# Feed-forward stage of a gated block rebuilt: tokens transposed one slot ahead, rows kept in place

### What does this kernel compute?

```python
xn = _layernorm(x, axis=-1)                       # x: 4 x 1024 tokens of 256
s = _L0_attn_ref(xn, w_qkv, w_out)                # causal attention, 16 heads of 16
for i in range(6):                                # the feed-forward stage, on xn
    h = gelu(xn @ W1[i].T + B1[i])                # 256 -> 1024
    xn = h @ W2[i].T + B2[i] + xn                 # 1024 -> 256
    if i < 5:
        xn = _layernorm(xn, LN_G[i], LN_B[i])
out = x + s * silu(xn)
```

### Which lines change?

`project` loses three copies per group (high parts, low parts and rows kept for the next stage), norms straight into `xres`, and splits the weights of the first feed-forward block as it goes. `mlp` holds transposed tokens for two slots instead of all, transposes every slot's rows one slot ahead from `xres`, has one output accumulator in PSUM instead of two, moves part of the norm to GpSimd, and spreads the first searches for row maxima over the last six slots instead of two, in PSUM banks of their own. The output rows stay in SBUF for `combine`; before they went to DRAM and came back. All loops of both stages are unrolled.

```diff
 def project(...):
-            keep_low(0, 0)          # DMA gtl -> xtl, one per group
...
+            for g in range(GROUPS):
+                if g + 2 < GROUPS:
+                    sp.wait_ge(normed, g + 1)
+                    load_x(g + 2)
+                    sp.wait_ge(piece_split, g + 1)
+                    weight_piece(sp, keep, w1t, w2t, 0, g + 2, piece_loaded)
+                for m in range(4):
+                    sp.wait_ge(part2_done, 4 * g + m + 1)
+                    rows = (qd if m < 2 else kd)[P * (m % 2):P * (m % 2) + P]
+                    sp.dma_start(rows[:, :, GT * g:GT * (g + 1)], part[m][:]).then_inc(part_stored[m], 16)
...
+                split_rest(g, 2)
+                split_rest(g, 3)
+                dve.wait_ge(piece_loaded[g % 2], 32 * (g // 2 + 1))
+                split_piece(nc, dve, keep, 0, g, piece_high, g + 1).then_inc(piece_split, 1)
...
-                    keep_high(g + 1, 1 - u)
-                    keep_rows(g + 1, 1 - u)
+def weight_piece(sp, keep, w1t, w2t, i, g, loaded):
+    w1v = w1t.rearrange("i (c p) h -> i p c h", p=P)
+    sp.dma_start(keep["raw1"][g % 2][:], w1v[i][:, :, P * g:P * (g + 1)]).then_inc(loaded[g % 2], 16)
+    sp.dma_start(keep["raw2"][g % 2][:], w2t[i, P * g:P * (g + 1), :]).then_inc(loaded[g % 2], 16)
+def split_piece(nc, dve, keep, par, g, high, high_count):
+    nc.vector.tensor_copy(w1h[:, :, cols], raw1[:])
+    nc.vector.tensor_copy(w2h[:, g, :], raw2[:]).then_inc(high, 1)
+    dve.wait_ge(high, high_count)
+    nc.vector.tensor_tensor(w1l[:, :, cols], raw1[:], w1h[:, :, cols].bitcast(F32), ALU.subtract)
+    return nc.vector.tensor_tensor(w2l[:, g, :], raw2[:], w2h[:, g, :].bitcast(F32), ALU.subtract)
 def mlp(...):
-        y_ps = [b.ps(f"m_y_ps{u}", [P, TILES, DIM]) for u in range(2)]
+        y_ps = b.ps("m_y_ps", [P, TILES, DIM])
+        s_ps = [b.ps(f"m_s_ps{k}", [P, BANK]) for k in range(2)]
...
+            def up(n):
...
+                tile = 6 * (k - 2)
+                for c in range(HALVES):
+                    for w, x in ((w1h, xth), (w1h, xtl), (w1l, xth)):
+                        m = nc.tensor.matmul(h_ps[n % 2][:], w[i % 2][:, c, k * P:(k + 1) * P], x[t % 2][:, c, :], ...)
+                        if t + 1 < SLOTS and 0 <= tile < HALVES * TILES:
+                            turn_tile(t + 1, tile)
+                        tile += 1
...
+            for tile in range(HALVES * TILES):
+                turn_tile(0, tile)
+            for n in range(CHUNKS + 2):
+                if n < CHUNKS:
+                    up(n)
+                for p in AT.get(n, ()):
+                    piece(p)
+                if n >= 2:
+                    down(n - 2)
 def combine(...):
-   nc.scalar.activation(gate[s][:], keep["f"][:, bass.ds(i, 1), :].squeeze(1), ACT.Silu)
+   nc.scalar.activation(gate[s][:], keep["xres"][:, bass.ds(i, 1), :].squeeze(1), ACT.Silu)
```

More of the change, by code:

```diff
@@ L129, in row_max, with project @@
     return nc.vector.reduce_max(mx[:, half, first:first + heads, qt], scores, AX_X)
-def project(nc, x, wqkv, scratch, keep):
+def weight_piece(sp, keep, w1t, w2t, i, g, loaded):
[3 more added lines that the diff above has]
+def split_piece(nc, dve, keep, par, g, high, high_count):
+    cols = slice(P * g, P * (g + 1))
+    w1h, w1l, w2h, w2l = (keep[n][par] for n in ("w1h", "w1l", "w2h", "w2l"))
+    raw1, raw2 = keep["raw1"][g % 2], keep["raw2"][g % 2]
+    nc.vector.tensor_copy(w1h[:, :, cols], raw1[:])
[3 more added lines that the diff above has]
+    return nc.vector.tensor_tensor(w2l[:, g, :], raw2[:], w2h[:, g, :].bitcast(F32), ALU.subtract)
+def project(nc, x, wqkv, w1t, w2t, scratch, keep):
     qd, kd, vd = scratch["q"], scratch["k"], scratch["v"]
-    xth, xtl, xres, y, ident = keep["xth"], keep["xtl"], keep["xres"], keep["y"], keep["ident"]
+    xres, ident = keep["xres"], keep["ident"]
     with ExitStack() as ctx:
@@ L139, in project @@
         w_raw = b.sb("p_w_raw", [P, HALVES, 3 * DIM])
-        wh, wl = (keep["shared"][n][:, 0:HALVES * 3 * DIM].rearrange("p (c n) -> p c n", c=HALVES) for n in range(2))
+        wh = b.sb("p_wh", [P, HALVES, 3 * DIM], F32R)
+        wl = b.sb("p_wl", [P, HALVES, 3 * DIM], F32R)
         gth = [b.sb(f"p_gth{u}", [P, HALVES, GT], F32R) for u in range(2)]
@@ L193, in store @@
[L193 to L199, removed]
-            keep_low(0, 0)
[L202 to L221, removed]
+            load_x(1)
+            for g in range(2):
+                weight_piece(sp, keep, w1t, w2t, 0, g, piece_loaded)
+            for g in range(GROUPS):
[8 more added lines that the diff above has]
+                    sp.dma_start(rows[:, :, GT * g:GT * (g + 1)], part[m][:]).then_inc(part_stored[m], 16)
+                sp.wait_ge(v_copied, g + 1)
+                sp.dma_start(vd.rearrange("(g j p) d -> g p j d", p=P, j=TILES)[g], vout[g % 2][:]).then_inc(v_stored[g % 2], 16)
@@ L243, in _, with inverse, statistics @@
             pool.wait_ge(half_ready, 3)
-            pool.sem_inc(part2_done, 4)
-            def inverse(g, u):
+            def inverse(g):
                 pool.wait_ge(var_ready, g + 1)
[L248 to L265, removed]
+                nc.gpsimd.tensor_tensor(rstd[g % 2][:], var[g % 2][:], keep["mhalf"][:], ALU.pow).then_inc(rstd_ready, 1)
+            inverse(0)
+            inverse(1)
+            for g in range(GROUPS):
+                for m in range(4):
+                    pool.wait_ge(part1_done, 4 * g + m + 1)
+                    if g:
+                        pool.wait_ge(part_stored[m], 16 * g)
+                    nc.gpsimd.tensor_tensor(part[m][:, 2, :], rest[m][:], part[m][:, 1, :], ALU.subtract).then_inc(part2_done, 1)
+                    if m == 1 and g + 2 < GROUPS:
+                        inverse(g + 2)
         @block.vector
         def _(dve):
[L270 to L276, removed]
+            def statistics(g):
+                u = g % 2
+                dve.wait_ge(x_loaded[u], 16 * (g // 2 + 1))
                 for j in range(TILES):
@@ L310, in _ @@
+            norm(0)
             dve.wait_ge(w_loaded, 16)
             nc.vector.tensor_copy(wh[:], w_raw[:]).then_inc(w_high, 1)
-            low(0, 0, 1)
+            low(0)
             dve.wait_ge(w_high, 1)
             nc.vector.tensor_tensor(wl[:], w_raw[:], wh[:].bitcast(F32), ALU.subtract).then_inc(w_split, 1)
[L315 to L330, removed]
@@ L332, in _ @@
-            pairs(dve, body)
+            statistics(1)
+            for g in range(GROUPS):
+                if g + 1 < GROUPS:
+                    norm(g + 1)
+                split_rest(g, 0)
+                split_rest(g, 1)
+                if g + 2 < GROUPS:
+                    statistics(g + 2)
+                if g + 1 < GROUPS:
+                    low(g + 1)
+                split_rest(g, 2)
+                split_rest(g, 3)
+                dve.wait_ge(piece_loaded[g % 2], 32 * (g // 2 + 1))
+                split_piece(nc, dve, keep, 0, g, piece_high, g + 1).then_inc(piece_split, 1)
@@ L351, in keep_high, with high @@
[L351 to L357, removed]
+            def high(g):
+                act.wait_ge(transposed, g + 1)
+                if g >= 2:
+                    act.wait_ge(v_done, g - 1)
+                nc.scalar.activation(gth[g % 2][:], tr_ps[:], ACT.Copy).then_inc(high_done, 1)
@@ L365, in part1 @@
             def part1(g, m):
-                act.wait_ge(rest_done, 4 * g + m + 5)
+                act.wait_ge(rest_done, 4 * g + m + 1)
                 nc.scalar.activation(part[m][:, 1, :], rest[m][:], ACT.Copy).then_inc(part1_done, 1)
[L369 to L384, removed]
-                        keep_high(g + 1, 1 - u)
-                    part1(g, 2)
-                    part1(g, 3)
-                    if not (last and u == 1):
-                        keep_rows(g + 1, 1 - u)
-                    act.wait_ge(v_done, g + 3)
-                    act.wait_ge(v_stored[u], 16 * p + 16)
-                    nc.scalar.activation(vout[u][:], v_ps[:], ACT.Copy).then_inc(v_copied, 1)
@@ L394, in _ @@
-            pairs(act, body)
+            high(0)
+            for g in range(GROUPS):
+                part0(g, 0)
+                part0(g, 1)
+                part1(g, 0)
+                if g + 1 < GROUPS:
+                    high(g + 1)
+                part1(g, 1)
+                part0(g, 2)
+                part0(g, 3)
+                part1(g, 2)
+                part1(g, 3)
+                act.wait_ge(v_done, g + 1)
+                if g >= 2:
+                    act.wait_ge(v_stored[g % 2], 16 * (g // 2))
+                nc.scalar.activation(vout[g % 2][:], v_ps[:], ACT.Copy).then_inc(v_copied, 1)
@@ L408, in transpose @@
                 i.then_inc(transposed, 1)
-            transpose(0, 0)
+            transpose(0)
             pe.wait_ge(w_split, 1)
-            def body(p, last):
-                for u in range(2):
-                    g = 2 * p + u
-                    pe.wait_ge(low_done, g + 2)
```

(295 more changed lines are left out.)

297 lines of the change are left out of this document (46 added, 251 removed).

### Where does the old version spend its time?

One profiled execution on the slowest core, in us unless ns is written; L12 is line 12 of the kernel. 1 busy time (PEld: TensorE's weight loads), 2 busy tenths in 40 slices (PEclk: granted clock), 3 DMA queues, 4 the chain that ended last, 5 costly groups with the idle time before them and its releaser, 6 DMA issues. The chain is left out here.

```text
span 1806.1 us, 33624 instructions
## 1 busy us (share of the span) xinstructions
PE 1716.2 (95%) x11664; PEld 1312.9 (73%) x11664; DVE 1149.1 (64%) x2325; ACT 958.0 (53%) x1364; POOL 323.2 (18%) x317
## 2 busy tenths in 40 slices
PE   6979999999999999999999999997999989999947
PEld 5869999999999989999999998875444433444236
DVE  7846666666666656666666643366877866877326
ACT  5834555555555545555555554432666665666723
POOL 3511111111111111111111111110121211121214
PEclk9989999999999999999999999998999998999969
DMA  6940000000000000000000050003474754574113
GB/s 206 306 140 13 12 17 16 13 12 17 13 9 12 17 16 12 13 17 12 16 12 12 0 83 24 23 24 64 76 112 75 109 84 73 88 107 73 48 57 137
DMA packets 104427, 97.97 MB, mean 54 GB/s; under 512 B 26636, under 2 KB 88588, under 8 KB 104316
## 3 DMA queue, kind: packets, MB, share of 16 engines
q1 hardware_dynamic: 104256, 96.39, 23.9%
q10 hardware_dynamic: 60, 0.10, 0.0%
HBM read 62.15 MB, written 29.62 MB: 51 GB/s over the span
## 5 line engine op out<-in xcount | busy, mean ns | idle before, releaser
L626 ACT ACTIVATE m_hid<-m_h_ps,m_b1s 128x512 f32<-128x512 f32 x384 | 264.3, 688 | 571.0 <-PE m_h_ps L752 558.9
L687 DVE TENSOR_TENSOR m_hidl<-m_hid,m_hidh 128x512 fp32r<-128x512 f32 x384 | 307.4, 809 | 323.9 <-ACT m_hidh L628 322.8
L129 DVE TENSOR_REDUCE mx<-a_s_ps 128x1 f32<-128x512 f32 (+3 forms) x570 | 341.2, 656 | 91.3 <-PE a_s_ps L117 87.8
L1003 ACT ACTIVATE a_prob<-a_st_ps 128x1024 f32<-128x1024 f32 (+1 forms) x320 | 289.9, 938 | 168.5 <-PE a_st_ps L1153 123.0
L752 PE MATMUL m_h_ps<-xth,shared 128*128 (+1 forms) x768 | 269.8, 397 | 12.3 <-DVE shared L655 12.2
L763 PE MATMUL m_y_ps<-shared,m_hidh 128*128 128x256 f32 x1536 | 277.9, 281 | 0.0
L628 ACT ACTIVATE m_hidh<-m_h_ps,m_b1s 128x512 fp32r<-128x512 f32 x384 | 261.8, 682 | 0.0
L763 PEld LDWEIGHTS m_y_ps<-shared,m_hidh 128*128 128x128 f32 x1536 | 246.6, 189 | 12.0 <-DVE m_hidl L687 0.4
L602 POOL TENSOR_TENSOR y<-y,m_b2s 128x1024 f32<-128x1024 f32 x47 | 112.8, 2400 | 708.3 <-DVE y L663 708.3
L763 PE MATMUL m_y_ps<-m_w2h,m_hidh 128*128 128x256 f32 x768 | 217.9, 284 | 0.6 <-DVE m_hidl L687 0.3
L763 PE MATMUL m_y_ps<-shared,m_hidl 128*128 128x256 f32 x768 | 215.8, 281 | 0.0
(11 more groups left out here) (115 smaller groups left out, 2648.3 us busy)
## 6 DMA issues: line engine op xcount, KB each, us to landing
q_parts<-p_part SPq DMA_DIRECT2D x16, 384.0 KB, 3.5
k_parts<-p_part SPq DMA_DIRECT2D x16, 384.0 KB, 3.0
m_raw<-w1t SPq DMA_DIRECT2D x48, 128.0 KB, 2.2
m_raw<-w2t SPq DMA_DIRECT2D x48, 128.0 KB, 2.4
shared<-q_parts SPq DMA_DIRECT2D x48, 128.0 KB, 4.6
shared<-k_parts SPq DMA_DIRECT2D x48, 128.0 KB, 7.7
a_qs<-q_parts SPq DMA_DIRECT2D x48, 128.0 KB, 4.6
a_ks<-k_parts SPq DMA_DIRECT2D x48, 128.0 KB, 7.4
```

The costliest lines, as they stand in the source:

```text
L129: return nc.vector.reduce_max(mx[:, half, first:first + heads, qt], scores, AX_X)
L626: nc.scalar.activation(hid[k % 2][:], h_ps[k % 2][:], ACT.Gelu, bias=b1s[s.par][:, k:k + 1])
L687: nc.vector.tensor_tensor(hidl[k % 4][:], hid[k % 2][:], hidh[k % 4][:].bitcast(F32), ALU.subtract).then_inc(low_done, 1)
L1003: nc.scalar.activation(prob[step % BUFS][:, j:j + heads, 0:hi - lo], unit_ps(unit), ACT.Exp).then_inc(exp_done, 1)
```

### How fast was the old version?

| What | Value |
|---|---|
| median time of the timed runs | 1802.11 us |
| span of the profiled execution | 1806.1 us |
| TensorE matmul busy (PE) | 1716.2 us, 95% |
| TensorE weight load busy (PEld) | 1312.9 us, 73% |
| VectorE busy (DVE) | 1149.1 us, 64% |
| ScalarE busy (ACT) | 958.0 us, 53% |
| GpSimd busy (POOL) | 323.2 us, 18% |
| DMA, whole span | 97.97 MB, mean 54 GB/s |
| PE busy, 365 to 567 us (feed-forward) | 202.00 of 202.00 us |
| PE busy, 90 to 110 us (seam into feed-forward) | 8.91 of 20.00 us |

### Faster or slower?

Run time went up by 1.6%.

The changed kernel takes 1831.49 us (median of four runs, 1827.5 to 1833.45) against 1802.09 us before (median of four runs): a ratio of 1.0158, 95% interval 1.0138 to 1.0179. It is slower by 29 us. The traced execution of the kernel before is the longest of its runs and that of the changed one the shortest, so the spans differ by 19.6 us only; the stages are compared by their lengths.

A forecast was written before the change was run, and what follows sets the result against it. TensorE was taken to bound the feed-forward stage. The terms summed 6 - 5 - 2 - 2 - 3 + 5 = -1 us, about 1801 us, no change; range 1786 to 1817 us.

The forecast's parts named there:

- the term for `project`: In `project`, four stores per group held until VectorE splits a weight piece might slow it: 0 to 12 us, counted +5 us.
- The transposes' cost: On TensorE in the feed-forward stage: 0.11 us each, interleaved or batched; 47 slots transpose where 40 did, +6 us.
- The fast end: Whole kernel: about 1788 us if a transpose behind a long product costs only 0.08 us; chance of faster 0.34.
- The turns of the engines' loops: On TensorE: unrolling removes a slow step and slow product at the loop's turn, about 0.25 us some 20 times: -5 us.
- The seam into the feed-forward stage: TensorE's 12.2 us wait entering the stage: weights already split, but first transposes and both their copies stand there: -2 us.
- The wait for row maxima: In the feed-forward part of the forecast: the wait of 2.3 us for row maxima goes, -2 us.
- The last store: At the feed-forward stage's end: the output rows' last store, a DMA like those taking 3.5 us, leaves: -3 us.

### Why was the prediction wrong?

The prediction said about 1801 us, no change; 1831.49 us was measured. The miss lies in the first stage, `project`: it came out 41 us above its term, and the feed-forward stage, which won 17.6 us where 6 us were counted, gave back 12 of them. The main cause of the outcome is the order of the sync engine's DMA queue in `project`: it waits until VectorE has split a group's weight piece before it sends that group's stores and the x load behind them. With the wait put behind the stores and the x loads sent one group earlier, and nothing else changed, the kernel took 1787.19 us, 44.3 us less than the change and 0.9% less than before.

- **The step that failed** is the term for `project`, "0 to 12 us, count +5 us". It measured +46.3 us. I had named the held stores, but let them cost at most 12 us over eight groups, without following who waits for them. It is a loop, from split to store to copy to next split: with the stores alone held, a group took 14.3 to 16.0 us where the kernel before took 9.9. And I missed a second thing in the same lines: the x loads stand behind the held stores, and the change sends them one group later. That alone made a group 15.8 us long, and both together 18.4 to 19.8 us. With only the stores freed the kernel gained 19.0 us, with only the x loads sent earlier 21.6 us.
- **The transposes' cost** was foreseen at 0.11 us each behind a long product, and is 0.12; in one batch it is 0.11. A slot, the eight chunks of one group of 512 tokens, took 23.24 us before, eight chunks of 2.80 us and 0.84 us for a batch of eight transposes. With 47 slots of 0.95 us instead of 40 of 0.84 us they cost 11 us more, where +6 was counted. The Trainium skill, page "TensorE: Matmul & The Clock Gate", section "LDWEIGHTS (loading the stationary operand)", has a rule, columns divided by 1.2, from which 107 ns are an estimate for the load of 128 columns of weights. The step of 0.11 us in the batch agrees with it; that the load sets the step was not tested.
- **The fast end** of the forecast, 1788 us with transposes of 0.08 us, does not follow from its terms: 47 slots at 8 x 0.08 us instead of 40 at 0.88 us give 1790 us.
- **The turns of the engines' loops** were to save 5 us when the loops were unrolled. I read one slow step at a turn and multiplied it by 20. The regular slots, at 2.80 us for each chunk and 0.84 us for the transposes, show no such cost. About as much was won, by luck and at one place: the two slots around the turn of the outer loop, near 670 us, took 51.0 us before and 46.1 us now.
- **The seam into the feed-forward stage**, where TensorE waited for weights to be split, was to save 2 us: from the table load to the first GELU it is 7.4 us before and after, as the transposes and their copies took the place of the split; the first two slots, which had waited for splits, won 3.9 us.
- **The wait for row maxima** was to save 2 us, with the first searches spread over six slots: the wait itself went. The last two slots won 5.5 us, but the four before them, which now carry most of the searches, lost 8.0 us, some 3.8 us of it (four times 0.95) for transposes that they did not have. In sum the six slots lost 2.5 us.
- **The last store** of the output rows, which now stay in SBUF, was to save 3 us: from the last chunk's first GELU to the table load of the next stage 11.1 us became 7.5 us. This held.
- **What I did not foresee**: the same products run faster. A chunk takes 2.76 us instead of 2.80, over 384 chunks 15 us, the largest gain in the stage, which won 17.6 us in all. Why the steps are shorter was not tested; operands lie elsewhere and loops are gone, and both stay open.

### What carries over to other kernels?

A wait that is put into one engine's DMA queue holds everything behind it (here for 81.7 us of a stage of 148), so ask of each new wait what stands behind it, and whether the engine that releases it needs any of that: if so, the delay returns in every group. A load that can leave early (here x, one group ahead) should never stand behind a wait for late work. Short transposes cost TensorE nearly the same behind a long product as in a row (0.12 and 0.11 us each here), so place them where their inputs are ready.

### What did the runs show of the hardware?

VectorE slows down beside GpSimd. The same subtraction of two SBUF operands takes 0.69 us alone and 2.31 us while GpSimd works through a float32 addition of its own (timeline of the changed kernel, VectorE and then GpSimd):

```profile
500.15 2.31 DVE L555 TENSOR_TENSOR m_hidl<-m_hid,m_hidh 128x512 fp32r<-128x512 f32 x1 [0.50 <-ACT m_hidh L505]
...
509.39 0.69 DVE L555 TENSOR_TENSOR m_hidl<-m_hid,m_hidh 128x512 fp32r<-128x512 f32 x1 [2.29 <-ACT m_hidh L505]
```

```profile
499.18 2.73 POOL L483 TENSOR_TENSOR xres<-xres,m_lnb 128x1024 f32<-128x1024 f32 x1
```

The Trainium skill, page "GPSIMD Engine Reference", section "1. Specifications", says that the SBUF interface is shared with VectorE, with contention when VectorE reads two SBUF inputs; the trace agrees, by a factor of 3.3 here. The split of a weight piece shows the same. Its subtraction of two SBUF operands takes 1.27 us in `project` while GpSimd works from 101.87 to 104.45 us, and 0.42 us in the last group there, after GpSimd has finished at 143.51 us:

```profile
102.16 1.27 DVE L147 TENSOR_TENSOR shared<-raw,shared 128x256 fp32r<-128x256 f32 x1
...
143.70 0.42 DVE L147 TENSOR_TENSOR shared<-raw,shared 128x256 fp32r<-128x256 f32 x1
```

So a whole split takes 3.0 us in most groups of `project`, and 1.3 us in the feed-forward stage (515.59 to 516.87 us).

TensorE is slower after a stall. After the idle 6.18 us before 100.58 us in the changed kernel its granted clock is 0.50, that is 1.2 GHz, until 104.5 us, and from the second on its products of 512 columns step by 0.43 us there; at 2.4 GHz they step by 0.23 us. Over 16 to 146 us the mean granted clock is 0.83, against 1.00 from 16 to 90 us of the kernel before. That this lengthened the groups is not shown: the copy that follows these products waited 5.49 us for a store, until 108.80 us, when TensorE's clock was back at 1.00.
